# Layer 0 of a fused 8-core kernel: log decays from cumulated sums held as bf16 rows

## What was changed

`upto * lda` and `lda_rep` are gone. Instead `lda` is written six times side by side (96 columns), and one float32 product with `upto` gives 96 rows of cumulated sums over a chunk's tokens: 4 chunks by 4 heads, twice, in three copies. VectorE cuts them into three bf16 parts (`cumulated`), between its first and its later additions of pre-activations. GpSimd lays them out by eight `tensor_scalar` operations on 96x128 pieces: `cum_row` (one for each head) and `cum_col` (one for each chunk). The log decays of a chunk are then one bf16 product of `cum_col` with `cum_row`, whose 32 constant rows (`later_blocks`) push part of the pairs that don't count far below zero; `GM` caps the decay at 1. The decays for earlier chunks come from a bf16 product of the constant `spread` with `cum`. Both forms serve the bf16 and the float32 sweeps. The last of the four blocks of `feed_back(1)` is moved behind the small products, there is a new place `small` for mixture units, and the 68 units are distributed anew. The setup gains two loads (`later_blocks`, 128 KB, and `cum_sides`) and three GpSimd copies and loses two; one raw buffer becomes memory of its own.

```diff
@@ -94,8 +94,14 @@
 
-START_BUFFERS = ("lda_rep", "act", "bT", "GM", "lda_upto", "dtx", "dtxe", "S", "t1")
-START_WEIGHTS = ("lda", "upto", "after", "ident", "ones")
+START_BUFFERS = ("act", "bT", "GM", "dtx", "dtxe", "S", "t1")
+START_WEIGHTS = ("ident", "ones")
+CUM_PARTS = 3
+PART_ROWS = 2 * HN
+CUM_ROWS = CUM_PARTS * PART_ROWS
+LATER_ROWS = P - CUM_ROWS
+FAR_BELOW = -2.0 ** 100
+ROW_HEAD, ROW_ONE, COL_CHUNK, COL_ONE, SPREAD = (slice(0, 4), slice(4, 8), slice(8, 12), slice(12, 16), slice(16, 28))
 BF16 = mybir.dt.bfloat16
@@ -120,9 +126,12 @@
             act=sb("act", [P, 4, TOK]), bT=sb("bT", [P, CK - 1, P]), Gm=sb("Gm", [P, CK, P]), decay=sb("decay", [P, CK, NHM, P]),
-            GM=sb("GM", [P, CK, NHM, P]), lda_upto=sb("lda_upto", [P, CK, NHM, P]), dtx=sb("dtx", [P, CK, DI]), dtxe=sb("dtxe", [P, CK - 1, DI]),
+            GM=sb("GM", [P, CK, NHM, P]), dtx=sb("dtx", [P, CK, DI]), dtxe=sb("dtxe", [P, CK - 1, DI]),
             S=sb("S", [P, CK - 1, DI]), E=sb("E", [P, 2, TOK]), t1=sb("t1", [P, 2, TOK]), g=sb("g", [P, 2, TOK]), rs=sb("rs", [P, TOK]),
-            lda_rep=sb("lda_rep", [P, HN - NHM, HF]), small=sb("small", [P, 2 * CK * NHM]), **{k: sb(k, [P, CK * NHM]) for k in ("dtr", "dt_w", "dt_abs", "dt", "lda", "dt_end")})
+            lda=sb("lda", [P, CUM_ROWS // HN, HN]), cum=sb("cum", [CUM_ROWS, P], BF16), cum_rest=sb("cum_rest", [CUM_ROWS - PART_ROWS, P]),
+            cum_row=sb("cum_row", [P, NHM, P], BF16), cum_col=sb("cum_col", [P, CK, P], BF16), cum_sides=sb("cum_sides", [CUM_ROWS, SPREAD.stop]),
+            spread=sb("spread", [CUM_ROWS, HN - NHM, HF], BF16), small=sb("small", [P, 2 * CK * NHM]),
+            **{k: sb(k, [P, CK * NHM]) for k in ("dtr", "dt_w", "dt_abs", "dt", "dt_end")})
         m["ident"], m["ones"] = mem["ident"], mem["ones"]
@@ -137,13 +146,14 @@
 
-                raw = [m[n][:, :, :, :].rearrange("p c h t -> p (c h t)")[:, k * (3 + TOK):(k + 1) * (3 + TOK)] for n, k in
-                       (("decay", 0), ("decay", 1), ("decay", 2), ("lda_upto", 0))]
+                raw = [m["decay"][:, :, :, :].rearrange("p c h t -> p (c h t)")[:, k * (3 + TOK):(k + 1) * (3 + TOK)] for k in range(3)]
+                raw.append(own_sb("raw", [P, 3 + TOK])[:, :])
+                later_blocks = own_sb("later_blocks", [P, 2, P])
                 conv_w, conv_b, vec = own_sb("conv_w", [P, 4, 4]), own_sb("conv_b", [P, 4]), own_sb("vec", [P, 4])
                 w_raw = mix["cbc"][:, 0:2, :]
                 wdt_raw = own_sb("wdt_raw", [P, 2, NHM])
                 prepare = prepare_memory(lambda name, shape: setup.enter_context(nc.sbuf_tensor("l3_" + name, shape, F32)), m)
-                setup_stage(nc, mem, A, x0, m, start, mix, f, prepare, bias_dram, prepared, w_in, w_dt, raw, conv_w, conv_b, vec, w_out, w_raw, wdt_raw)
+                setup_stage(nc, mem, A, x0, m, start, mix, f, prepare, bias_dram, prepared, w_in, w_dt, raw, conv_w, conv_b, vec, w_out, w_raw, wdt_raw, later_blocks)
 
@@ -168,7 +178,7 @@
 def starting_weights(pool, m, start):
-    for k in START_WEIGHTS[1:]:
+    for k in START_WEIGHTS:
         whole = tuple(slice(None) for _ in m[k].shape)
...
@@ -273,7 +283,9 @@
             for dst, src in ((vec[:, :], A["vec"]), (w_raw, A["w_r"]), (wdt_raw[:, :, :], A["w_rdt"]), (w_out[:, :, :], A["w_out"]), (w_dt[:, :], A["w_dt"]),
-                             (m["dtb"][:, :], A["dt_bias"]), (m["a_neg"][:, :], A["A_log"]), (m["upto"][:, :], A["upto"]), (m["after"][:, :], A["after"])):
+                             (m["dtb"][:, :], A["dt_bias"]), (m["a_neg"][:, :], A["A_log"]), (m["upto"][:, :], A["upto"]), (m["after"][:, :], A["after"]),
+                             (m["cum_sides"][:, :], A["cum_sides"]),
+                             (later_blocks[:, :, :], A["later_blocks"])):
                 sp.dma_start(dst, src).then_inc(s["mixer_loaded"], 16)
...
@@ -321,6 +333,9 @@
             starting_weights(pool, m, start)
+            pool.tensor_copy(m["cum_row"][:, :, :], later_blocks[:, 0, :][:, None, :].to_broadcast([P, NHM, P]))
+            pool.tensor_copy(m["cum_col"][:, :, :], later_blocks[:, 1, :][:, None, :].to_broadcast([P, CK, P]))
+            pool.tensor_copy(m["spread"][:, :, :], m["cum_sides"][:, SPREAD][:, :, None].to_broadcast([CUM_ROWS, HN - NHM, HF]))
             pool.wait_ge(signal["pick_spread"], 16)
@@ -566,10 +581,11 @@
 
-FILL = {0: dict(head=2, mid=2, cross=1, own=4, tail=4), 1: dict(fed=1, head=4, mid=2, cross=2, own=3, tail=3), 2: dict(fed=1, head=5, mid=2, cross=2, own=2, tail=4),
-        3: dict(fed=1, head=2, mid=1, own=1, tail=1), 4: dict(fed=1, head=2, mid=1, own=1, tail=1), 5: dict(fed=1, head=2, mid=1, own=1, tail=1),
-        6: dict(fed=1, head=2, mid=1, own=1, tail=1)}
-PLACES = ("fed", "head", "mid", "cross", "own", "tail")
+FILL = {0: dict(head=2, mid=2, cross=1, own=4, tail=4), 1: dict(fed=1, head=2, small=2, mid=3, cross=1, own=4, tail=2),
+        2: dict(fed=1, head=2, small=2, mid=3, cross=1, own=4, tail=2), 3: dict(fed=1, head=1, small=1, mid=1, own=1, tail=1),
+        4: dict(fed=1, head=1, small=1, mid=1, own=1, tail=1), 5: dict(fed=1, head=1, small=1, mid=1, own=1, tail=1),
+        6: dict(fed=1, head=1, small=1, mid=2, own=1, tail=1)}
+PLACES = ("fed", "head", "small", "mid", "cross", "own", "tail")
 
...
@@ -661,6 +677,7 @@
     UP_BANKS = (6, 7)
+    cum_bank = ps[5][0:CUM_ROWS, 0:P]
 
...
@@ -715,10 +732,11 @@
 
-                def feed_back(q):
+                def feed_back(q, which=range(len(PRE))):
                     if k:
                         need(pe, "fed_back", k - 1, q + 1)
-                    for n, p in enumerate(PRE):
+                    for n in which:
+                        p = PRE[n]
                         for h in range(2):
@@ -735,22 +753,27 @@
                     last.then_inc(s["dt_mm"], 1)
-                    feed_back(1)
+                    feed_back(1, range(3))
                 if w is not None and k == 0:
                     pe.wait_ge(loaded, 16 * (len(w["loads"]) - MIX_FIRST))
                 fill(k, "head")
 
                 need(pe, "lda_done", k, 1)
-                pe.matmul(small_bank[:, 0:HN], m["after"][:, :], lda[:, :], start=True, stop=True)
-                pe.matmul(small_bank[:, HN:2 * HN], m["ones"][:, :], lda[:, :], start=True, stop=True).then_inc(s["small_mm"], 1)
+                pe.matmul(cum_bank, lda[:, :, :].rearrange("p r h -> p (r h)"), m["upto"][:, :], start=True, stop=True).then_inc(s["cum_mm"], 1)
+                pe.matmul(small_bank[:, 0:HN], m["after"][:, :], lda[:, 0, :], start=True, stop=True)
+                pe.matmul(small_bank[:, HN:2 * HN], mem["ones"][:, :], lda[:, 0, :], start=True, stop=True).then_inc(s["small_mm"], 1)
+                if fed:
+                    feed_back(1, range(3, 4))
+                fill(k, "small")
 
                 def log_decays(c):
-                    need(pe, "upto_done", k, c + 1)
+                    need(pe, "row_done", k, NHM)
+                    need(pe, "col_done", k, c + 1)
                     if c >= 2:
                         need(pe, "decay_done", k, c - 1)
                     elif fed:
                         need(pe, "pre_done", k, c + 1)
-                    pe.matmul(ps[D_BANK[c]][:, :], m["after"][:, :], lda_upto[:, c, :, :].rearrange("p h t -> p (h t)"),
+                    pe.matmul(ps[D_BANK[c]][:, :], m["cum_col"][:, c, :], m["cum_row"][:, :, :].rearrange("k h t -> k (h t)"),
                               start=True, stop=True).then_inc(s["d_mm"], 1)
@@ -759,6 +782,7 @@
                 need(pe, "act_done", k, 2)
+                need(pe, "cum_cut", k, 2)
                 for c in range(CK):
@@ -786,13 +810,13 @@
 
-                need(pe, "rep_done", k, 1)
+                need(pe, "cum_cut", k, 4)
                 for q in range(2):
                     need(pe, "dtx_done", k, 2 * q + 2)
                     for c in range(max(1, 2 * q), 2 * q + 2):
                         for j in range(2):
                             heads = slice((c - 1) * NHM + 2 * j, (c - 1) * NHM + 2 * j + 2)
-                            last = pe.matmul(past_bank(q, c, j), m["lda_rep"][:, heads, :].rearrange("p h f -> p (h f)"), m["upto"][:, :], start=True, stop=True)
+                            last = pe.matmul(past_bank(q, c, j), m["spread"][:, heads, :].rearrange("k h f -> k (h f)"), m["cum"][:, :], start=True, stop=True)
                     last.then_inc(s["e_mm"], 1)
@@ -864,11 +888,13 @@
             for k, m in enumerate(sweeps):
-                need(pool, "lda_done", k, 1)
+                sides = m["cum_sides"]
+                row_head, row_one, col_chunk, col_one = (sides[:, part] for part in (ROW_HEAD, ROW_ONE, COL_CHUNK, COL_ONE))
+                need(pool, "cum_cut", k, 4)
+                for h in range(NHM):
+                    pool.tensor_scalar(m["cum_row"][0:CUM_ROWS, h, :], m["cum"][:, :], row_head[:, h:h + 1], row_one[:, h:h + 1], ALU.mult, ALU.add).then_inc(s["row_done"], 1)
```

(46 more changed lines are left out.)

## The computation

```python
def step(carry, inp):
    state, y_prev = carry
    xBC = silu(xBC_t + y_prev @ W_rxbc.T)
    dtr = silu(dt_t + y_prev @ W_rdt.T)
    ...
    dt = softplus(dtr + dt_bias)
    dA = exp(dt * A)
    state = state * dA[:, :, None, None] + dt[:, :, None, None] * x_h[:, :, :, None] * B_hn[:, :, None, :]
    y = (state * C_hn[:, :, None, :]).sum(-1) + D_param[None, :, None] * x_h
    g = y * silu(z_t)
    yn = g * rsqrt(mean(g * g) + EPS) * norm_w
    out_t = yn @ W_out.T
```

## The kernel as it stood

| quantity | value |
|---|---|
| time, median of 3 runs | 480.34 us (479.99 to 482.09) |
| profiled execution, its own time | 483.0 us |
| its span, slowest core (core 3) | 481.2 us |
| spans of all 8 cores | 467.1 to 481.2 us |
| granted clock, core 3; dies | 0.902; 0.910 and 0.945 |
| busy PE, DVE, ACT, POOL | 410.6, 332.6, 310.9, 180.8 us |
| stretch of the bf16 sweeps | about 52 to 127 us of the span |
| stretch of the float32 sweeps | about 127 to 230 us of the span |
| one float32 sweep (start to start) | 152.2 to 178.1 us |

### Profiler output for the unedited kernel

One profiled execution on the slowest core, in us unless ns is written; L12 is line 12 of the kernel. 1 busy time (PEld: TensorE's weight loads), 2 busy tenths in 40 slices (PEclk: granted clock), 3 DMA queues, 4 the chain that ended last, 5 costly groups with the idle time before them and its releaser, 6 DMA issues. The chain is left out here.

```text
span 481.2 us, 8494 instructions; the slowest of 8 cores (467.1 to 481.2 us)
## 1 busy us (share of the span) xinstructions
PE 410.6 (85%) x2819; PEld 261.3 (54%) x2819; DVE 332.6 (69%) x889; ACT 310.9 (65%) x725; POOL 180.8 (38%) x194
## 2 busy tenths in 40 slices
PE   4979678898998999888378859999999779999994
PEld 2558334343666666656134635366666426777772
DVE  3697385859577878788484445688882439889873
ACT  5398855666464728274633656499992649888882
POOL 3238423030230706070291012447300148887830
PEclk9696889999999999999878889989999988888886
DMA  8756481000000000000078603743000045000000
GB/s 207 210 157 203 146 240 23 2 0 2 0 1 1 1 1 0 1 2 0 2 174 248 241 1 82 180 92 89 3 2 0 23 125 116 3 1 2 1 2 23
DMA packets 15025, 31.39 MB, mean 65 GB/s; under 512 B 4884, under 2 KB 9316, under 8 KB 14180
## 3 DMA queue, kind: packets, MB, share of 16 engines
q1 hardware_dynamic: 14980, 30.82, 23.5%
HBM read 28.84 MB, written 1.97 MB: 64 GB/s over the span
## 5 line engine op out<-in xcount | busy, mean ns | idle before, releaser
L1682 ACT ACTIVATE l_sc<-l_sc,l_nmax 128x512 f32<-128x512 f32 (+3 forms) x128 | 81.1, 636 | 14.7 <-DVE l_nmax L1747 14.3
L1747 DVE CUSTOM_DVE_ANT_0 l_sc<-bank,l_gb 128x512 f32<-128x512 f32 (+3 forms) x128 | 72.2, 584 | 15.2 <-PE bank L1622 14.7
L1629 PE MATMUL bank<-ident,l_sc 128*128 128x128 f32 x416 | 74.8, 300 | 4.2 <-ACT l_sc L1682 3.2
L1629 PEld LDWEIGHTS bank<-ident,l_sc 128*128 128x128 f32 x416 | 55.6, 152 | 23.4 <-ACT l_sc L1682 14.6
L1715 POOL TENSOR_TENSOR l_gb<-l_position_bias,l_gate 128x512 f32<-128x512 f32 x56 | 58.5, 1062 | 14.7 <-DVE l_nmax L1747 14.7
L1622 PE MATMUL bank<-k_stack,q_stack 96*128 96x512 bf16 (+3 forms) x128 | 46.6, 374 | 0.8 <-DMA k_stack<-l_parts_dram_k 0.8
L869 POOL TENSOR_TENSOR l_lda_upto<-l_upto,l_lda 128x512 f32<-128x512 f32 x16 | 16.1, 1039 | 72.7 <-DVE l_lda L1015 72.7
L1609 DVE COPY l_PT<-bank 128x512 f32<-128x512 f32 (+3 forms) x64 | 37.6, 587 | 3.9 <-PE bank L1629 3.3
L689 PE MATMUL bank<-l_xe,l_position_bias 128*128 128x512 f32 x64 | 33.4, 652 | 3.6 <-PEq L43 3.6
L1639 PE MATMUL bank<-l_PT,l_vm 128*32 128x128 f32 x832 | 32.5, 297 | 0.9 <-DVE l_PT L1609 0.9
L1607 ACT ACTIVATE l_PT<-bank 128x512 f32<-128x512 f32 (+3 forms) x64 | 32.0, 500 | 0.0
(11 more groups left out here) (392 smaller groups left out, 918.0 us busy)
## 6 DMA issues: line engine op xcount, KB each, us to landing
l_position_bias<-l_bias_rows_dram SPq DMA_DIRECT2D x16, 448.0 KB, 5.6
l_position_bias<-in_w SPq DMA_DIRECT2D x2, 2048.0 KB
l_xe<-moe_pick SPq DMA_DIRECT2D x1, 2048.0 KB, 10.9
l_position_bias<-moe_coef SPq DMA_DIRECT2D x1, 2048.0 KB, 10.7
l_share<-l_share_dram SPq DMA_DIRECT2D x4, 512.0 KB, 6.8
q_stack<-l_parts_dram_q SPq DMA_DIRECT2D x2, 864.0 KB
k_stack<-l_parts_dram_k SPq DMA_DIRECT2D x6, 288.0 KB
l_parts_dram_q<-l_parts SPq DMA_DIRECT2D x6, 128.0 KB, 1.8
```

Of the source, the lines that this page charges most:

```text
L1629: last = pe.transpose(ps[TURN_BANKS[n % NTURN]][:, j * P:(j + 1) * P], sc[:, n % RING_TILES, j * P:(j + 1) * P], mem["ident"][:, :])
L1682: act.activation(sc[:, n % RING_TILES, 0:k], sc[:, n % RING_TILES, 0:k], ACT.Exp, scale=-1.0, bias=nmax[:, n:n + 1], accum_out=rsum[:, i, ...
L1747: dve.tensor_tensor_reduce(sc[:, n % RING_TILES, 0:k], mem["ps"][SCORE_BANKS[n % NBUF]][:, 0:k], b, 1.0, 3e38, ALU.add, ALU.min, nmax[:, n ...
```

## Forecast, written ahead of the run

Seven strictly successive sweeps were taken to bound the kernel, TensorE alternating with VectorE on the float32 chain. Four float32 sweeps saving 7.2 us, bf16 sweeps cancelling, less 1 us setup, gave 6 us: 474.5 us, range 469 to 481.

## On the chip

Change in run time: +5.6%.

The changed kernel took 507.78 us (median; 507.07 to 530.24), beside 481.21 us for the kernel before: a ratio of 1.0559, with a 95% interval of 1.0461 to 1.0658. It is slower, and 27 us above the upper end of the range forecast. The longest time, 530.24 us, is an execution in which the cores of one die ran at a lower granted clock than the others, and the ratio leaves such executions out. Measured once more on another occasion it took 499.75 us beside 476.95 us (ratio 1.0473, 1.0437 to 1.0509).

What follows compares the result with a forecast made beforehand.

Steps and rivals of the forecast that it cites:

- its sum for a float32 sweep: Float32 sweeps: 3.6 us of TensorE saved against a longer way from lda to the first decay, 1.8 us net per sweep.
- The term of 1.8 us per float32 sweep: Net gain counted for each of four float32 sweeps from cheaper bf16 products, 7.2 us in all.
- its own 3.6 less 0.6: Per float32 sweep: 3.6 us of TensorE passes saved; the first exponential some 0.6 us later.
- The way from `lda`: From lda to the first decay: a product, four VectorE operations (about 1 us), five to eight GpSimd operations of about 0.3 us.
- The bf16 sweeps: No log-decay pass saved; a longer chain of perhaps 0.7 us each, given back by fill moved out of head and tail.
- Setup: Before the first sweep: added loads and copies cost about 1 us.
- The way named as strongest for a slower kernel: VectorE and ScalarE set float32 sweeps; cutting and laying out add 1 us to each of seven, setup 1 us: 488 us; slower 0.14.

## Afterwards

### Why the prediction was wrong

The forecast was 474.5 us, 6 us faster; the kernel became 26.6 us slower (507.78 beside 481.21), and 22.8 us slower when measured again (499.75 beside 476.95).

**The main cause, shown.** The change moved GpSimd's other work, not only the work it was about. Laying the rows out ends, in the float32 sweeps, just as VectorE starts `dt_end`, a product of two small operands in SBUF on the critical path. Behind the laying out GpSimd has further additions in its queue: two `keep` additions, which bring the stored output of the last sweep up to date, and one of an expert's output. They follow back to back, and `dt_end` took 3.2 to 3.4 us instead of 0.17 to 0.7 in the last three sweeps. In the kernel before, the `keep` additions began when `dt_end` was nearly done, and the expert additions ran beside VectorE's first two decay products, which in these sweeps took 1.8 to 2.9 us together; in the changed one they take 1.3. So the change moved a meeting that was there already to a worse place. With the same arithmetic but the `keep` additions at the start of the sweep and the expert additions behind `dt_end`, the kernel took 482.96 us where the changed one takes 499.75. Beside the kernel before, measured with each, that is 6.4 us slower instead of 22.8, so 16.4 of the 22.8 us. The wait for `dt_end` alone, with the `keep` additions left where they were, gave 490.57 us. The step of the forecast that failed is its sum for a float32 sweep: it priced the replaced work and the longer way behind `lda`, and put at nothing, without a reason, what stands behind the replaced work in GpSimd's queue.

**What the block turns into.** `dt_end` is longer by 3.2 us, but a sweep is longer by 5.1 us on the mean (30.3 against 25.2), since TensorE, busy only 0.36 us in a stretch of 2 us, then has half its clock (0.50) for over 6 us: in the fifth sweep it was busy 23.5 to 23.8 us instead of 21.0 with the same products. When the changed kernel was measured again, all eight cores showed this in each of the last three sweeps; with the `keep` additions at the start of the sweep and the expert additions behind `dt_end`, no core had half the clock in sweeps 4 to 6. The sum had no such loss in it.

**The port.** The Trainium skill, page "SBUF — State Buffer", section "Who interferes with whom", states that a VectorE instruction with two SBUF inputs contends with a GpSimd instruction that reads SBUF, that issue order decides who waits, and that the loser blocks for the whole instruction. The traces agree in part: `dt_end`, with two SBUF operands, is held up, and `dtxe`, with one operand in PSUM, takes 0.42 us beside a running addition. They differ on order and size: `dt_end`, recorded as starting 0.02 us ahead of the first addition, waited all the same, and for three in a row (3.41 us); in the kernel before, made to start the additions ahead of `dt_end`, it waited for one only (0.60 us). The measurement decides: the price of a meeting can be the length of the whole back-to-back run.

**The term of 1.8 us per float32 sweep was too large.** With the `keep` additions at the start of the sweep and the expert additions behind `dt_end` in both kernels, these sweeps take 25.2 us in the new form and 26.0 in the old: 0.8 us. A pass did get as cheap as forecast (two log-decay products in bf16 within 0.59 us, so about 0.21 us apart, forecast 0.22). But TensorE's busy time in such a sweep fell from 23.4 to 21.0 us, 2.4 us where 3.6 were forecast, and the sweep by 0.8 us only: the rest became waiting. The forecast came from 3.6 to 1.8 us without a term for this; its own 3.6 less 0.6 makes 3.0. The way from `lda` holds one size that was wrong: a GpSimd operation takes 0.45 us, not 0.3, so the eight take 3.46 us; the four cuts take 1.2 us. In all it came out as forecast: the first exponential starts 7.5 us after ScalarE's first operation of the sweep instead of 6.8, close to the 0.6 us forecast.

**The bf16 sweeps do not cancel.** The forecast had the longer chain given back by the moved mixture units. That holds for the second and third sweep together (1.0 us less, 1.0 us more); with the old table of units they are 2.9 and 3.4 us longer and the kernel takes 505.37 us. It fails in the first, which is 3.4 to 4.1 us longer. There are no fed-back products in it to put beside the cutting, and on six cores TensorE stood about 1.6 us waiting for the columns that GpSimd lays out (`cum_col`) before its first log-decay product; where the other 2 us or so go was not traced.

**Setup.** The first sweep starts 52.3 to 52.9 us into the span in the runs of the new form and 50.5 to 51.5 us in those of the old, 1 to 2 us later where 1 us was forecast. With the additions out of `dt_end`'s way, setup and the first sweep together cost 5.6 us and the float32 sweeps give back about 2, on the mean of the cores. That explains between 3 and 4 of the 6.4 us by which this kernel is still slower than the one before; the rest was not traced.

**The way named as strongest for a slower kernel** (VectorE and ScalarE set the sweeps, the chain costs 1 us in each, 488 us) was not the main one either. Freed TensorE time did turn into waiting, but the fifth and sixth sweep rose by 4.4 and 4.8 us, and fell below those of the kernel before once the additions stood elsewhere.

**What stays open:** when `dt_end` is passed over by several additions and when by one. The kernel before, made to start the additions ahead of `dt_end`, lost 1.3 us, not the 8.5 or more that were expected, so the collision alone, without the timing of the changed kernel, is not enough. And why four cores ran at a clock of 0.81 through sweeps 2 to 4 in the first measurement; the second had none of it and was still 22.8 us slower than before.

### What to carry to other kernels

When work on an engine is replaced, list what stands behind it in that engine's queue and see, from the timeline, what each of these instructions will now run beside; here a 0.17 us product in the wrong company cost more than all passes saved. GpSimd work that only has to be done some time in a loop is best put where VectorE reads PSUM or idles: here an expert addition beside products with an operand in PSUM left each of them at 0.42 us. The way to test it is to move it and change nothing else. And a small operation is not as cheap as its size suggests: on GpSimd one of 96x128 in bf16 took 0.45 us where a product of 128x512, with four times as many elements in a partition, took 1.04.

### What the runs showed of the hardware that was not expected

- A VectorE product of 128x16 with both operands in SBUF took 3.41 us beside three back-to-back additions of GpSimd, 1.3 us beside one, 0.60 us when it came 0.5 us into the first of two, and 0.17 us beside none.
- After a stall of 2.1 us of TensorE (busy 0.36 of 2 us) the granted clock was 0.50 for over 6 us, at full load.
- Granted clocks of 0.81 held for over 80 us on cores 0, 1, 4 and 5 in the first measurement, with 1.00 on the other four in sweeps 2 and 3; when the kernel was measured again no core had 0.81 in these sweeps. The Trainium skill, page "TensorE: Matmul & The Clock Gate", section "Seeing it yourself", states such a level, 13/16, for a whole die once three of its cores run dense matmuls. The level agrees with the 0.81 here; but here it was two cores of each die, while the other two had 1.00.
